# Statistics moved to other heads, and ten looped batches written out as a straight program, in a gated attention and mixture-of-experts kernel

### Which function is being tuned?

```python
ln = layernorm(layernorm(x), gamma_lat, beta_lat)     # 256 tokens of a batch
xn = layernorm(ctx_1024, gamma_media, beta_media)     # its 77 media rows
q  = ln @ Wq + bq
k, v = split(concat([xn, ln], axis=1) @ Wkv + bkv)    # 333 keys
out = softmax(q @ k.T / sqrt(128)) @ v                # per head
x = x + tanh(g_xattn) * (out @ Wo + bo)
# then: layernorm, sigmoid router, best group of two, top 2 of 8 experts,
# silu(x @ w_gate) * (x @ w_up) @ w_down, a shared expert, gated by tanh(g_ffn)
x = x + tanh(g_ffn) * (routed + shared)
```

### What was edited?

Two things are changed. The table `LATER` (all batches but 0) gets two more entries: the two token statistics of the batch two ahead are made at head 2 and the media statistics at head 5, where all three stood at head 6; `statistics` is split in two functions for that. For batch 0 both stay at head 6. And on PE, ACT, DVE and POOL the loop over batches 4 to 13 is replaced by the same steps written out, so that all of them have constants where the loop had registers.

```diff
-LATER = dict(recip=0, z0=1, z12=2, turn0=3, turn1=4, hi=4, lo=5, media=3)
+LATER = dict(recip=0, z0=1, z12=2, turn0=3, turn1=4, hi=4, lo=5, media=3, stats=2, mstats=5)
...
                 for i in range(TT):
                     dve.bn_stats(stats[:, i, :], latents(b, i)).then_inc(bn_ready, 1)
+
+            def media_statistics(b):
+
                 dve.wait_ge(media_in, 16 * (b + 1))
                 dve.bn_stats(stats[0:MEDIA, 2, :], ctx_in[:, :]).then_inc(bn_ready, 1)
...
-                if h == 6 and _live(b + 2, BATCH):
+                if h == _when(b)["stats"] and _live(b + 2, BATCH):
                     statistics(b + 2)
+                if h == _when(b)["mstats"] and _live(b + 2, BATCH):
+                    media_statistics(b + 2)
...
-            for b in range(1, LOOP0):
+            for b in range(1, ROUTED + 1):
                 for h in range(HEADS):
                     step(b, h, b % 2)
                     if b == 1 and h == 0:
                         consts_made()
-            with dve.Fori(LOOP0, ROUTED, 2) as b:
-                for q in range(2):
-                    for h in range(HEADS):
-                        step(b + q, h, q)
```

### What did one profiled run look like?

The page is one execution under the profiler, slowest core; times in us unless marked ns, Lnnn a source line. Parts: engine busy times, 40 slices in busy tenths (PEclk is TensorE's granted clock), DMA queues, the critical chain, the costliest instruction groups (busy, mean ns, idle before and its releaser), DMA issues. The chain is left out here.

```text
span 943.9 us, 23577 instructions
## 1 busy us (share of the span) xinstructions
PE 880.7 (93%) x6288; PEld 812.3 (86%) x6288; DVE 699.3 (74%) x1846; ACT 655.1 (69%) x1699; POOL 684.1 (72%) x1030
## 2 busy tenths in 40 slices
PE   4899999999999999999999999999999949999985
PEld 3799999999898989898979898989899848899985
DVE  4766767787877887788778877887887628777665
ACT  5787887878776877687768776777786732365643
POOL 3875667787877787778777877787777855777576
PEclk9999999999999999999999999999999979999998
DMA  7665668544453535353535353535353438898792
GB/s 214 136 151 141 184 131 182 115 88 113 72 121 65 114 68 121 63 116 67 122 62 116 67 123 61 118 64 124 66 117 74 99 86 252 245 337 260 209 292 90
DMA packets 255700, 123.79 MB, mean 131 GB/s; under 512 B 213740, under 2 KB 235487, under 8 KB 255584
## 3 DMA queue, kind: packets, MB, share of 16 engines
q1 hardware_dynamic: 244864, 101.18, 47.0%
q0 software_dynamic: 8064, 21.25, 6.1%
q10 hardware_dynamic: 2656, 0.14, 0.2%
HBM read 39.87 MB, written 33.63 MB: 78 GB/s over the span
## 5 line engine op out<-in xcount | busy, mean ns | idle before, releaser
L509 POOL TENSOR_TENSOR pn<-prob,rinv 128x333 f32<-128x333 f32 x256 | 192.2, 773 | 145.4 <-DVE rinv L1065 144.6
L516 POOL TENSOR_TENSOR pl<-pn,ph 128x333 f16<-128x333 f32 x256 | 201.8, 811 | 0.0
L670 ACT ACTIVATE prob<-ps_s,nmax 128x333 f32<-128x333 f32 x128 | 69.2, 541 | 114.7 <-DVE nmax L872 112.9
L664 ACT ACTIVATE ph<-prob,rinv 128x333 f16<-128x333 f32 x256 | 134.7, 590 | 0.4 <-DVE rinv L1065 0.4
L1236 PE MATMUL ps_ar<-pth,v_hi 128*128 128x256 f16 (+1 forms) x384 | 106.6, 278 | 1.2 <-DVE o_lo L1032 1.2
L1236 PE MATMUL ps_ar<-pth,v_lo 128*128 128x256 f16 (+1 forms) x384 | 104.9, 273 | 0.0
L1236 PE MATMUL ps_ar<-ptl,v_hi 128*128 128x256 f16 (+1 forms) x384 | 104.8, 273 | 0.0
L866 DVE SCALAR_TENSOR_TENSOR v_lo<-ps_g,vscale,v_hi 128x512 f16<-128x512 f32 (+1 forms) x96 | 71.6, 745 | 42.0 <-ACT v_hi L656 41.8
L670 ACT ACTIVATE prob<-ps_g,nmax 128x333 f32<-128x333 f32 x128 | 69.0, 539 | 27.9 <-DVE nmax L872 26.7
L1236 PE MATMUL ps_k<-ln_hi,w_hi 128*128 128x334 f32 x256 | 82.0, 320 | 3.0 <-DVE ln_lo L1145 3.0
L682 ACT ACTIVATE o_hi<-ps_ar,bvs 128x256 fp32r<-128x256 f32 x128 | 60.9, 476 | 33.9 <-PE ps_ar L1236 26.7
(11 more groups left out here) (390 smaller groups left out, 3224.2 us busy)
## 6 DMA issues: line engine op xcount, KB each, us to landing
xin<-by_first SPq DMA_DIRECT2D x32, 130.0 KB, 3.1
xin<-by_second SPq DMA_DIRECT2D x14, 260.0 KB, 3.5
x_all<-in_x_dram SPq DMA_DIRECT2D x7, 512.0 KB, 4.2
rows_turned<-x2t_hi SPq DMA_DIRECT2D x13, 256.0 KB, 2.4
rows_turned<-x2t_lo SPq DMA_DIRECT2D x13, 256.0 KB, 2.4
w_hi<-rows_turned SPq DMA_DIRECT2D x13, 256.0 KB, 3.4
w_lo<-rows_turned SPq DMA_DIRECT2D x13, 256.0 KB, 3.8
x_all<-by_first SPq DMA_DIRECT2D x12, 260.0 KB, 4.1
```

Of the source, the lines that this page charges most:

```text
L509: pool.tensor_tensor(pn[:, i, 0:KEYS], prob[:, h % 2, i, 0:KEYS], rinv[:, h % 2, i:i + 1].to_broadcast([P, KEYS]), ALU.mult).then_inc(norm ...
L516: pool.tensor_tensor(pl[:, h % 2, i, 0:KEYS], pn[:, i, 0:KEYS], ph[:, h % 2, i, 0:KEYS], ALU.subtract).then_inc(pl_ready, 1)
L664: act.activation(ph[:, par, i, 0:KEYS], prob[:, par, i, 0:KEYS], ACT.Identity, scale=rinv[:, par, i:i + 1]).then_inc(ph_ready, 1)
L670: act.activation(prob[:, h % 2, i, 0:KEYS], ps_s[i][:, 0:KEYS], ACT.Exp, bias=nmax[:, h % 2, i:i + 1], accum_out=rsum[:, i:i + 1]).then_in ...
```

### How long did it take before?

| | before |
|---|---|
| timed runs | 942.22, 943.57, 948.62 us; median 943.57 |
| profiled execution, its own time | 945.7 us |
| its span, first to last instruction | 943.9 us |
| PE, PEld busy | 93%, 86% of the span |
| DVE, ACT, POOL busy | 74%, 69%, 72% |
| mean granted clock of PE | 0.987 |
| DVE idle before `nmax` with nothing shown that it waits for | 11.8 us in 4 places |
| PE waiting for DVE's `q_lo` | 13.7 us in 16 places |

### What happened to the run time?

Faster: a run takes 1.5% less time than it did.

The changed kernel takes 930.75 us (median of five runs; 929.13 to 932.89), against 943.57 us before (median of five, 942.22 to 948.62): a ratio of 0.9852, 95% interval 0.9831 to 0.9874. That is inside the forecast range and 1.75 us above the forecast. The profiled execution's span fell from 943.9 to 928.9 us, by 15.0.

The account below looks back on a forecast made before the run. PE was taken as the bound, held up in the looped batches. The terms -20.4 - 1.3 + 7.0 = -14.7 us, taken from the median 943.57, gave 929 us, with an 8-in-10 range of 921 to 935.

Parts of the forecast that it names:

- straight program: Term for writing out batches 4 to 13 without the loop: -20.4 us.
- statistics out of head 6: Term: less DVE work ahead of head 7's first maximum saves PE 0.12 us in batches 3 to 13, -1.3 us.
- into head 2: Term: two token statistics in a pauseless DVE chain make PE begin head 5 0.54 us late, batches 1 to 13, +7.0 us.
- Batch 3 as the price of a straight batch: Batches 4 to 13 each taken at batch 3's 44.80 us: 448.0 against 468.37 us, so -20.4.
- The branch, 9.0: Part of the 20.4 us: long passes where the loop goes back four times, with DVE standing up to 3.1 us; 9.0 us.
- Head 7, 9.0: Part of the 20.4 us: head 7 0.90 us longer in the loop, mostly `shift` at 1.05 instead of 0.15; 9.0 us.
- The rival that they are hidden: Token statistics in head 2 make PE wait for nothing new: 922 us, chance 0.17.
- Media into head 5: One statistic moved to head 5 delays head 6's first maximum, 0.45 us in all, hidden by DVE's full us of slack.
- `shift` and `copy_rows` meeting: In head 6, `shift` blocked by `copy_rows` ends at most 0.63 us later; 0 to 0.21 us a batch, taken as 0.
- the rival that the stop at head 7 stays: `shift` meets `copy_rows` at full price, so PE still loses time at head 7: 935 or 932 us, chance 0.20.
- Fetching: Loading the straight code's some 60 pages: put at nothing; slower rival, 969 us at 0.66 a page, chance 0.06.

Follow-up runs that it names:

- e4: Changed kernel with the two token statistics at the end of head 1 instead of head 2; 926.72 us, ratio 0.9811.
- f2: Kernel before, statistics at head 6, with DVE alone written out straight and PE, ACT, POOL looped; 929.39 us, ratio 0.9846.
- f3: Kernel before, statistics at head 6, with POOL alone written out straight and PE, ACT, DVE looped; 941.38 us, ratio 0.9977.
- g2: e1 with three tiny DVE memsets right behind `ln_lo` of head 5 in batches 4 to 13; 925.57 us, ratio 0.9794.
- g3: e1 with one unused DVE maximum over 180 elements before `ln_lo` of head 5 in batches 4 to 13; 924.87 us, ratio 0.9795.
- e1: Changed kernel (straight program) with all three statistics back at head 6; 926.14 us, ratio 0.9815.
- e2: Changed kernel's statistics at heads 2 and 5, but the two-batch loop kept on all four engines; 941.79 us, ratio 0.9979.
- e3: Changed kernel with the two token statistics at the end of head 0 instead of head 2; 924.27 us, ratio 0.9803.
- f1: e3 with PE alone keeping the loop, DVE, ACT and POOL straight; 924.41 us.
- f4: Kernel before, statistics at head 6, with ACT alone written out straight and PE, DVE, POOL looped; 936.75 us, ratio 0.9925.
- g1: e1 with three tiny DVE memsets before `ln_lo` of head 5 in batches 4 to 13; 924.54 us, ratio 0.9783.
- g4: e1 with one unused DVE maximum over 180 elements right behind `ln_lo` of head 5 in batches 4 to 13; 925.06 us, ratio 0.9801.

### Why was the prediction right, and where its reasons were not?

**Total.** Forecast -14.7 us; from batch 1's start to batch 14's the trace shows 588.01 - 602.52 = -14.5. The span fell by 15.0 and the median by 12.8: the profiled execution of the kernel before took 2.1 us more than its median, and the interval of the ratio allows 11.9 to 15.9. That the sum came within 0.2 us is partly luck: the terms, each below, were off by +1.7 (straight program), -0.9 (statistics out of head 6) and -0.7 us (into head 2), and these cancel.

Batch 0 lost 1.25 us, of which the forecast had nothing. PE's head 2 of batch 0 takes 6.51 us instead of 4.96 in the changed kernel, in e4, f2, f3, g2 and g3, and 4.96 in before, e1, e2, e3, f1, f4, g1 and g4. Its code is the same in all. The granted clock (the last number but two) tells them apart: over this head it is 0.74 in the six, 1.00 in the others. The windows of the head, before and in the changed kernel:

```profile
36.42:41.38 4.96, 4.96 (x34) 4.43 (x34) 2.86 (x7) 4.68 (x12) 4.73 (x9) 1.00 0.56 115
```

```profile
36.15:42.66 6.51, 6.51 (x33) 5.96 (x34) 2.96 (x7) 5.35 (x13) 6.27 (x10) 0.74 0.66 104
```

For some 3.4 us of the head (2 x 0.26 x 6.51) PE ran at the lower of its two levels (1.2 GHz for 2.4). It had stood 3.41 us waiting for `q_lo` ahead of this head in the changed kernel, 1.85 us before. Why the clock fell there in six kernels and not in the others is **open**, and it makes kernels of equal steps differ by 1.5 us.

**Batch 3 as the price of a straight batch: size off.** Forecast -20.4; e1 has -18.7. Head 7 fell to 6.30, not to batch 3's 6.21, which is 0.9 us over ten batches; the rest is a few hundredths a batch in heads 0 and 6. About 0.4 of the 0.9 is batch 13 alone, where `copy_rows` started 5.07 us into head 6 and not 4.12.

**The branch, 9.0: right in place, nearly in size.** Heads 0 and 1 fell by (7.18 - 6.54) + (4.75 - 4.59) = 0.80 a batch, 8.0 us. f2 and f4 add that it is DVE's stop; ACT's lies beneath.

**Head 7, 9.0: near in size (8.0 measured, 7.10 to 6.30), wrong in its reason.** I said that the straight program brings `shift` back to 0.15. It doesn't: batch 3 is the odd one, and `shift` takes 0.96 in e1 and 0.60 in the changed kernel. What the straight program changes is `copy_rows`, which comes 0.7 us earlier. The step that failed is the reading of the earlier trace rows as what straight code does; one batch was taken for ten. Batch 3 came to 6.21 with the first meeting and an early `shift`, e1's batches to 6.30 without the first meeting and with a held `shift`: that the two are so near is luck. The loop's 0.9 was also not the loop's alone, as e2 shows: it falls to 6.17 in the loop if the statistics leave head 6, with both meetings still there. The sum of separate terms held only because the terms were taken in the order in which the change makes them.

**Statistics out of head 6, 1.3: too small.** In the straight program head 7 goes from 6.30 to 6.08, 2.2 us in ten batches. The forecast took batch 3's 0.12.

**Two statistics into head 2, 7.0: right, chain and all.** Head 4 takes 5.13 to 5.14 in batches 3 to 13 (5.14 forecast), with PE beginning 0.05 us after `q_lo` (0.06 forecast). Batch 1 lost nothing and batch 2 0.41, so it is 6.3 us in all. The rival that they are hidden is refuted; e1 and e3, without them there, have 4.60.

**Media into head 5; `shift` and `copy_rows` meeting: hidden, as said.** Heads 5 and 6 did not grow. The meeting took place: `copy_rows` ran from 287.19 to 288.22 in batch 5 and `shift` from 287.63 to 288.23, so it was held by 0.45 us. None of that reaches PE: `q_lo` of head 7 ends at 293.95, 0.77 us before PE begins the next head, where the forecast had it 0 to 0.21 us late. Head 7 stays at 6.08, the length of a free PE. The timeline of POOL there:

```profile
287.19 1.03 POOL L443 TENSOR_TENSOR raw<-raw,one 128x512 f32<-128x512 f32 x1
```

So the rival that the stop at head 7 stays had the meeting right and its price wrong.

**Fetching: nothing.** Packets went from 116 to 118 in all (33 + 83 before, 54 + 64 after): on q14 the straight program took fewer, which fits a loop that fetches again what it goes back to. f1 shows that PE's part is free. The Trainium skill ("Runtime: NRT & Kernel Launch", Instruction fetch mechanics) calls a page's crossing mostly hidden and a taken branch out of the window a stall. The trace agrees on the branch: no long pass is left without one, and up to 3.1 us a time were lost with one. "Mostly" may be right too, since DVE has single stops in straight code that nothing in the profile explains. In e3 head 4 of batch 5 takes 4.70 us instead of 4.60, behind this row of DVE:

```profile
268.68 0.51 DVE L866 TENSOR_REDUCE nmax<-ps_s 128x1 f32<-128x333 f32 x1 [0.30 <-PE ps_g L1230]
```

PE began these scores at 267.40, and DVE's first maximum follows such a start in 0.74 us where it waits for PE alone, so they were there by 268.14. At the same place g3 and g4 stand 0.46 us, and the head takes 4.86. That these are crossings is likely, not shown. The 0.66 us of the earlier trace rows, which the forecast took for such a stop, are so in part only: PE began those scores at 90.70, so DVE waited for them until 91.44, and 0.42 us are left.

A stop of ACT in e1 that looks alike is a plain wait. It stood 1.01 us in head 7 of batch 13 with nothing shown, and that head took 6.71 instead of 6.29. The two rows are of ACT and of POOL:

```profile
644.26 1.10 ACT L717 ACTIVATE raw<-x_all,shift,rstd 128x256 f32<-128x256 f32 x2 [1.01 <-issue]
```

```profile
643.15 1.03 POOL L443 TENSOR_TENSOR raw<-raw,one 128x512 f32<-128x512 f32 x1
```

This code of ACT waits for `copy_rows` (`zcopied`), which was 0.95 us late in that batch and ended at 644.18, 0.08 before ACT began.

**After batch 14's start** the changed kernel is 1.7 us shorter, with the same code. That was not followed; the other kernels take 272.1 to 274.6 us there, so 1.7 is within what this stretch varies by itself.

### What carries over to other kernels?

Where one engine is the bound, the place of a small piece of work on another engine is worth more than its duration: 0.66 us cost 0.53 a batch in a chain without pause and nothing two heads earlier, so look for the stretch where that engine waits for somebody, ahead of the wait. Terms of a change that act on the same stop (here a loop and a placement, both on head 7) must be priced together, since each alone may remove it. One batch of straight code is a thin sample where the order of two instructions hangs on a tenth of a microsecond: read two or three, and ask of each short row whether it was lucky.

### What of the hardware was not expected

- A vector instruction of 0.15 us that starts with a 1.03 us one of POOL, or inside it, lasts until that ends (1.05, 1.02, 0.96, 0.60); started 0.08 us ahead it takes its 0.15, and the next vector instruction is held instead. POOL's takes 1.03 either way.
- Longer ones slow each other: `ln_lo` from 0.84 to 1.35 us, two `pn` from 1.45 to 2.10. In these kernels that happened whenever `ln_lo` started at most 0.66 us ahead of `pn`, and never from 0.67 on.
- At a loop's branch DVE stood 2.5 to 3.1 us and ACT up to 1.9, of which about 2 us reached the steps; PE lost nothing that a step shows (f1).
- In the loop, head 4 is 0.17 to 0.22 us longer on account of DVE's looped code alone: it stays in f3 and f4 and is gone in f2. Where DVE is looped it stands 0.21 us before the first maximum of head 4 in every batch, and where it is straight only in the single stops above.
